# The last stage's two quantisings in one chain, its rounding constants on ScalarE, its residual on TensorE; one table set named ahead of the second attention

## What was changed

In the second attention ScalarE names one table set, `natural_log_exp_and_others`, ahead of the loop. The feed-forward is written anew as `ffn2`, unrolled over its 16 pairs. Hidden rows of pair i and input rows of pair i + 2 lie side by side in one buffer of 60 blocks, and each step of the quantising runs once over both, but for the two that read different sources. The step that made the rounding constants (maximum with 1, times ROUND / 2) is replaced by a Relu on ScalarE with scale ROUND / 2 and bias -ROUND / 2; the missing ROUND / 2 is added and subtracted as the scalar of two scalar_tensor_tensor operations. VectorE makes the next pair's hidden product while ScalarE works on the constants, which ScalarE takes up after the SiLU of the pair after. TensorE adds x by a product of the identity and X in the group of the down product, ScalarE copies the sum to SBUF, and the store reads that copy. The first two pairs' inputs are quantised together.

```diff
+            nc.scalar.preload_act_table_set("natural_log_exp_and_others")
             act.wait_ge(clear, CLEARED + 1)
             cycles(act, cycle)
...
+            def normalise(parts):
...
+                own.wait()
+                nc.vector.tensor_scalar(cst[:, at].bitcast(I32), y[:, at].bitcast(I32), 0x7F800000, None, ALU.bitwise_and
+                                        ).then_inc(cst_ready, 1)
+                return at
+
+            def round_off(k, at):
+
+                dve.wait_ge(cst_kept, k + 1)
+                own.mark(nc.vector.scalar_tensor_tensor(out=grid[:, at], in0=cst[:, at], scalar=HALF, in1=y[:, at],
+                                                        op0=ALU.add, op1=ALU.add))
+                own.wait()
+                own.mark(nc.vector.scalar_tensor_tensor(out=grid[:, at], in0=grid[:, at], scalar=HALF, in1=cst[:, at],
+                                                        op0=ALU.subtract, op1=ALU.subtract))
+                own.wait()
+                wait(dve, h_turned, k - 1)
+                nc.vector.tensor_tensor(q[:, at], grid[:, at], bc(scale[:, at].unsqueeze(2), [P, at.stop - at.start, 16]), ALU.mult
+                                        ).then_inc(q_ready, 1)
...
+            for i in range(ND):
+                dve.wait_ge(hid_ready, 2 * i + 2)
+                dve.wait_ge(q_ready, i + 1)
+                parts = [(hid[:].rearrange("p t (b s) -> p (t b) s", s=16), slice(NX, NX + NH))]
+                if i + 2 < ND:
+                    parts = [(inputs(2 * i + 4, 2), slice(0, NX))] + parts
+                at = normalise(parts)
+                if i + 1 < ND:
+                    hidden(i + 1)
+                round_off(i + 1, at)
...
+            def constants(k, at):
+                act.wait_ge(cst_ready, k + 1)
+                nc.scalar.activation(cst[:, at], cst[:, at], ACT.Relu, bias=less[:], scale=HALF).then_inc(cst_kept, 1)
...
+            def keep_result(i):
+                act.wait_ge(down_made, i + 1)
+                wait(act, stored[i % 2], 16 * (i // 2))
+                nc.scalar.copy(res[i % 2][:].rearrange("p t d -> p (t d)"), PA[:, 7, 0:2 * D]).then_inc(res_kept, 1)
...
+            for i in range(ND):
+                if i + 2 < ND:
+                    keep_input(i + 2)
+                keep_hidden(i)
+                if i + 2 < ND:
+                    silu(i + 2)
+                if i + 1 < ND:
+                    constants(i + 2, slice(0 if i + 3 < ND else NX, NX + NH))
+                keep_result(i)
...
+                if i + 2 < ND:
+                    up_product(i + 2)
+                wait(pe, res_kept, i)
                 for t in range(2):
+                    pe.wait_ge(hqT_kept, 2 * i + t + 1)
+                    out = PA[:, 7, t * D:(t + 1) * D]
+                    nc.tensor.matmul(out, ident[:], X[:, 2 * i + t], start=True, stop=False)
                     for k in range(IC):
                         rows = min(P, I - k * P)
+                        last = nc.tensor.matmul(out, hqT[t][0:rows, k], dT[0:rows, k], start=False, stop=(k == IC - 1))
                 last.then_inc(down_made, 1)
```

More of the change, by code:

```diff
@@ L104, in build @@
         attention1(nc, const, X, XN, ident, identb, PA, NT, (slot, topw, slot_y, TOP))
-        ffn(nc, wT, dT, X, XN, out_d, ident, PA, NT)
+        ffn2(nc, wT, dT, X, XN, out_d, ident, PA, NT)
 class Link:
@@ L1475, with ffn2 @@
 QUANTIZE_OWN = 9
-def ffn(nc, wT, dT, X, XN, out_d, ident, PA, NT):
+def ffn2(nc, wT, dT, X, XN, out_d, ident, PA, NT):
     D = P
@@ L1483, in ffn @@
     LASTC = I - (IC - 1) * P
+    ND = NT // 2
+    NX, NH = 2 * D // 16, 2 * I // 16
+    HALF = ROUND / 2
     with phase(nc) as new_sem, ExitStack() as c:
         sb = lambda n, s, d=FP32: c.enter_context(nc.sbuf_tensor("f_" + n, s, d))
-        sem = lambda n, ahead=True: new_sem("f_" + n, ahead)
-        NB1, NB2 = 2 * D // 16, 2 * I // 16
-        xq = sb("xq", [P, 2, D]); xqT = sb("xqT", [P, 2, P])
+        sem = lambda n: new_sem("f_" + n, False)
+        hid = sb("hid", [P, 2, I])
         sg = [sb(f"sg{t}", [P, I]) for t in range(2)]
-        hid = sb("hid", [P, 2, I]); hq = sb("hq", [P, 2, I])
+        amax, scale, inv = (sb(n, [P, NX + NH]) for n in ("amax", "scale", "inv"))
+        y, cst, grid, q = (sb(n, [P, NX + NH, 16]) for n in ("y", "cst", "grid", "q"))
+        less = sb("less", [P, 1])
+        xqT = [sb(f"xqT{p}", [P, 2, P]) for p in range(2)]
@@ L1491, in ffn @@
         hqT = [sb(f"hqT{t}", [P, IC, P]) for t in range(2)]
[L1492 to L1497, removed]
@@ L1498, in ffn @@
-        stored = sem("stored")
+        res = [sb(f"res{p}", [P, 2, D]) for p in range(2)]
+        own_sem, less_ready, cst_ready, cst_kept, q_ready = (sem(n) for n in ("own", "less_ready", "cst_ready", "cst_kept", "q_ready"))
+        x_turned, xqT_kept, up_made, sg_ready, hid_ready = (sem(n) for n in ("x_turned", "xqT_kept", "up_made", "sg_ready", "hid_ready"))
+        h_turned, hqT_kept, down_made, res_kept = (sem(n) for n in ("h_turned", "hqT_kept", "down_made", "res_kept"))
+        stored = [sem(f"stored{p}") for p in range(2)]
@@ L1499, in ffn, with wait, tiles @@
         nc.all_engine_barrier()
         block = c.enter_context(nc.Block())
[L1501 to L1510, removed]
+        def wait(eng, sem, n):
+            if n > 0:
+                eng.wait_ge(sem, n)
+        def tiles(flat):
+            return flat.rearrange("p (t b) s -> p t (b s)", t=2)
         @block.vector
         def _(dve):
[L1514 to L1536, removed]
-                for t in range(2):
[L1538 to L1551, removed]
@@ new lines, in _ @@
+            own = Count(dve, own_sem)
+            def normalise(parts):
+                first, last = parts[0][1].start, parts[-1][1].stop
+                at = slice(first, last)
+                for src, b in parts:
+                    own.mark(nc.vector.tensor_reduce(amax[:, b], src, AX.X, ALU.max, apply_absolute_value=True))
+                own.wait()
+                own.mark(nc.vector.tensor_scalar(scale[:, at], amax[:, at], 1.0 / 6.0, 1e-12, ALU.mult, ALU.max))
+                own.wait()
+                own.mark(nc.vector.reciprocal(inv[:, at], scale[:, at]))
+                own.wait()
+                own.mark(nc.vector.tensor_scalar(inv[:, at], inv[:, at], 1.0 - 2.0 ** -22, None, ALU.mult))
+                own.wait()
+                for src, b in parts:
+                    own.mark(nc.vector.tensor_tensor(y[:, b], src, bc(inv[:, b].unsqueeze(2), [P, b.stop - b.start, 16]), ALU.mult))
+                own.wait()
+                nc.vector.tensor_scalar(cst[:, at].bitcast(I32), y[:, at].bitcast(I32), 0x7F800000, None, ALU.bitwise_and
+                                        ).then_inc(cst_ready, 1)
+                return at
@@ new lines, in hidden, with inputs @@
+            def hidden(i):
+                for t in range(2):
+                    dve.wait_ge(sg_ready, 2 * i + t + 1)
+                    ins = nc.vector.tensor_tensor(hid[:, t], sg[t][:], PA[:, 2 + 2 * t, 0:I], ALU.mult)
+                    ins.then_inc(hid_ready, 1)
+            def inputs(first, n):
+                return XN[:, first:first + n].rearrange("p t (b s) -> p (t b) s", s=16)
+            nc.vector.memset(less[:], -HALF).then_inc(less_ready, 1)
+            at = normalise([(inputs(0, 4), slice(0, 2 * NX))])
@@ new lines, in _ @@
+            round_off(0, at)
+            hidden(0)
+            for i in range(ND):
[8 more added lines that the diff above has]
+                round_off(i + 1, at)
@@ new lines, in _, with keep_input, silu, keep_hidden @@
+        @block.scalar
+        def _(act):
+            def constants(k, at):
+                act.wait_ge(cst_ready, k + 1)
+                nc.scalar.activation(cst[:, at], cst[:, at], ACT.Relu, bias=less[:], scale=HALF).then_inc(cst_kept, 1)
+            def keep_input(i):
+                if i >= 2:
+                    act.wait_ge(x_turned, i)
+                    act.wait_ge(up_made, 2 * (i - 2) + 2)
+                else:
+                    act.wait_ge(x_turned, 1)
+                o = 2 * P * i if i < 2 else 0
+                nc.scalar.copy(xqT[i % 2][:].rearrange("p t q -> p (t q)"), PA[:, 0, o:o + 2 * P]).then_inc(xqT_kept, 1)
+            def silu(i):
+                for t in range(2):
+                    act.wait_ge(up_made, 2 * i + t + 1)
+                    wait(act, hid_ready, 2 * i - 1 + t)
+                    nc.scalar.activation(sg[t][:], PA[:, 1 + 2 * t, 0:I], ACT.Silu).then_inc(sg_ready, 1)
+            def keep_hidden(i):
+                act.wait_ge(h_turned, i + 1)
+                wait(act, down_made, i)
+                for t in range(2):
+                    nc.scalar.copy(hqT[t][:, 0:IC - 1], PA[:, 5 + t, 0:(IC - 1) * P].rearrange("p (c q) -> p c q", q=P))
+                    nc.scalar.copy(hqT[t][0:LASTC, IC - 1], PA[0:LASTC, 5 + t, (IC - 1) * P:IC * P]).then_inc(hqT_kept, 1)
+            def keep_result(i):
```

(56 more changed lines are left out.)

## The program it belongs to

```python
def fp4_quant_dequant(x):              # blocks of 16 along the last dimension
    xb = x.reshape(shape[:-1] + (shape[-1] // BLOCK, BLOCK))
    scale = jnp.maximum(jnp.max(jnp.abs(xb), axis=-1, keepdims=True) / 6.0, 1e-12)
    xn = xb / scale
    idx = jnp.searchsorted(_MID, jnp.abs(xn))
    return (_GRID[idx] * jnp.sign(xn) * scale).reshape(shape)

def fp4_linear(x, w):
    return jnp.einsum('bsk,nk->bsn', fp4_quant_dequant(x), fp4_quant_dequant(w))

# feed-forward of the second layer, H, I = 128, 352
gate, y = fp4_linear(xn, w_gate), fp4_linear(xn, w_up)
h = jax.nn.silu(gate) * y
x = x + attention + fp4_linear(h, w_down)
```

## Baseline

| what | value |
|---|---|
| median of 3 runs | 1052.66 us (1050.91 to 1060.65) |
| the profiled execution, its time | 1059.87 us |
| the profiled execution, its span | 1058.2 us |
| VectorE / TensorE / ScalarE busy | 783.9 / 771.5 / 603.0 us |
| ScalarE busy, 720 to 760 us (second attention) | 36.57 of 40 us |
| VectorE busy, 720 to 760 us | 31.81 of 40 us |
| TensorE busy, 720 to 760 us, granted clock | 34.61 of 40 us, 1.00 |
| VectorE busy, 990 to 1000 us (feed-forward) | 9.79 of 10 us |
| ScalarE busy, 990 to 1000 us | 2.18 of 10 us |
| TensorE busy, 990 to 1000 us, granted clock | 6.80 of 10 us, 0.83 |
| table loads at L1240 and at L1242 | 36 of 1283 ns each |

### Its profile

The page is one execution under the profiler, slowest core; times in us unless marked ns, Lnnn a source line. Parts: engine busy times, 40 slices in busy tenths (PEclk is TensorE's granted clock), DMA queues, the critical chain, the costliest instruction groups (busy, mean ns, idle before and its releaser), DMA issues. The chain is left out here.

```text
span 1058.2 us, 28427 instructions
## 1 busy us (share of the span) xinstructions
PE 771.5 (73%) x9088; PEld 624.9 (59%) x9089; DVE 783.9 (74%) x1518; ACT 603.0 (57%) x1641; POOL 337.5 (32%) x349
## 2 busy tenths in 40 slices
PE   4980889898988878927112788898888995676674
PEld 3860889898888878917001455565555553454453
DVE  7469999997887947071554678777787654999996
ACT  4360676676677656620045799999999963222221
POOL 3048888887700000000165535354450000000000
PEclk9995999898989988967555799999999998888888
DMA  9702677676756755500111101111010000000000
GB/s 317 301 30 85 172 215 200 183 223 196 215 160 183 203 166 154 168 11 1 41 45 35 38 23 38 28 31 35 25 38 5 3 3 2 5 15 11 14 15 21
DMA packets 90552, 96.66 MB, mean 91 GB/s; under 512 B 12658, under 2 KB 63410, under 8 KB 90418
## 3 DMA queue, kind: packets, MB, share of 16 engines
q10 hardware_dynamic: 20736, 37.76, 12.8%
q1 hardware_dynamic: 61490, 40.40, 12.5%
q0 software_dynamic: 8192, 16.79, 5.2%
HBM read 65.54 MB, written 29.36 MB: 90 GB/s over the span
## 5 line engine op out<-in xcount | busy, mean ns | idle before, releaser
L349 POOL DMA_INDIRECT slot_x<-X,slot x128 | 188.2, 1470 | 88.2 <-DVEq L739 46.3
L605 ACT ACTIVATE z_hid<-banks,z_b1T 128x128 f32<-128x128 f32 x576 | 165.2, 372 | 55.2 <-PE banks L481 50.9
L492 PE MATMUL banks<-z_w2T,z_hid 128*128 x1152 | 166.3, 290 | 31.2 <-ACT z_hid L605 30.7
L481 PE MATMUL banks<-z_xT,z_w1s 128*128 128x128 f32 x1152 | 160.0, 284 | 21.2 <-ACT z_xT L590 20.8
L492 PEld LDWEIGHTS banks<-z_w2T,z_hid 128*128 128x128 f32 x1152 | 149.1, 202 | 36.5 <-issue 35.5
L481 PEld LDWEIGHTS banks<-z_xT,z_w1s 128*128 128x128 f32 x1152 | 148.2, 201 | 21.7 <-ACT z_xT L590 21.2
L1076 POOL DMA_INDIRECT a_rows<-slot_y,slot x128 | 122.1, 954 | 56.0 <-issue 34.9
L1294 DVE TENSOR_REDUCE a_mx<-banks 128x4 f32<-128x512 f32 x128 | 79.5, 683 | 63.6 <-PE banks L1109 63.6
L834 DVE TENSOR_TENSOR XN<-z_S,z_V 128x2048 f32<-128x2048 f32 x16 | 36.0, 2288 | 72.0 <-ACT z_S L564 72.0
L1248 ACT ACTIVATE a_PT<-banks 128x512 f32<-128x512 f32 x128 | 65.4, 595 | 15.4 <-PE banks L1129 15.4
L1182 PE MATMUL banks<-c_wqkv,a_xT 128*128 128x384 f32 x64 | 32.9, 600 | 49.8 <-issue 45.3
(11 more groups left out here) (268 smaller groups left out, 1768.2 us busy)
## 6 DMA issues: line engine op xcount, KB each, us to landing
z_w1s<-in_w1T ACTq DMA_DIRECT2D x144, 256.0 KB
slot_x<-z_yo SPq DMA_DIRECT2D x18, 512.0 KB, 9.6
z_xin<-slot_x SPq DMA_DIRECT2D x144, 64.0 KB, 2.7
slot_y<-z_yo SPq DMA_DIRECT2D x144, 64.0 KB
z_w2T<-in_w2T SPq DMA_DIRECT2D x4, 1024.0 KB, 15.6
XN<-in_L_attn_x SPq DMA_DIRECT2D x4, 512.0 KB, 6.1
slot_x<-X,slot POOLq DMA_INDIRECT x128
X<-in_L_attn_x SPq DMA_DIRECT2D x4, 512.0 KB, 7.9
```

The source lines that it names most:

```text
L349: nc.gpsimd.indirect_dma_start(out=slot_x, out_offset=bass.IndirectOffsetOnAxis(ap=slot[:, t, k:k + 1].bitcast(U32), axis=0), in_=X[:, t], ...
L481: last = nc.tensor.matmul(PA[:, j % 2, f * P:(f + 1) * P], w1s[:, j % NWB, f * P:(f + 1) * P], xT[:, j // 2 % 2, (j % 2) * P:(j % 2 + 1) * ...
L492: last = nc.tensor.matmul(PA[:, 3 + u % 2, (j % 2) * D:(j % 2 + 1) * D], hid[:, j % 2, f * P:(f + 1) * P], w2T[:, bass.ds(e, 1), f * D:(f ...
L605: last = nc.scalar.activation(hid[:, j % 2, f * P:(f + 1) * P], PA[:, j % 2, f * P:(f + 1) * P], ACT.Gelu, bias=b1T[:, bass.ds(e, 1), f:f ...
```

## On the chip

Change in run time: +0.91%.

The changed kernel takes 1063.03 us (median of 4 runs, 1060.55 to 1068.84) against 1053.84 us before (4 runs, 1050.91 to 1060.65): a ratio of 1.0091, 95% interval 1.0054 to 1.0128. It is slower by about 9 us. The two profiled executions have nearly the same span, 1058.7 us after and 1058.2 before, but the first layer, which the change does not touch, ended 7.6 us earlier in the trace after (497.0 against 504.6 us). So the stages are compared by themselves.

What follows compares the result with a forecast made beforehand. It took VectorE and TensorE to help close ScalarE's attention turn, and VectorE, over 90% busy, to pace the last stage. 1052.7 less 10 (attention) less 6 (last stage: 18.3 - 3 - 9) gave 1037 us, range 1020 to 1053.

Steps and rivals of the forecast that it cites:

- The attention, forecast at 10 us: Second attention: of 2.56 us off ScalarE, about 0.25 us a turn, 7 us over 28 turns, plus 3 in the last turns.
- 18.3 us off VectorE, with the merging neutral: Last stage: rounding constants, 11.7 us, and addition of x, 6.6 us, leave VectorE; merging gains about what lost interleaving costs.
- The constants outlast the hidden product that covers them by 0.2 us: Last stage: ScalarE's constants run some 0.2 us a pair longer than the hidden product, 3 us in all.
- The clock: slow in five or six of 16 pairs, 1.7 us each, 9 us: Last stage: constants stand behind SiLU and up product; VectorE waits some 1.7 us where that is slow, 9 us in all.
- The strongest way to a slower time: Last stage: lower clock throughout, 27 us of waits against 15 gained, attention gives nothing, 1065 us; slower had chance 0.08.

## Looking back

### Why the prediction was wrong

The main cause of the slower time: the change moved the next pair's hidden product, and the rounding constants, to the middle of VectorE's chain. Both stand behind SiLU and so need an up product whose inputs are the rows that the chain's previous round has just quantised: it can start only when the chain's new round starts. TensorE has then been idle for 3.33 us, its granted clock falls to 0.50 as it begins, and in pair after pair the transposes and about half of the up product run at 1.2 GHz. VectorE waits 1.35 us of each 10.23 us. With TensorE kept busy by products that nobody reads, the clock stayed at 1.00, the pair took 8.99 us and the kernel 1046.14 us; with the constants back on VectorE and the hidden product after the rounding, the clock still fell, VectorE waited for nothing, and the kernel took 1049.6 us. Each of these two kernels takes away one half of the cause, the slow clock or the place in the chain, and either is below the 1053 us of before; the change as it stands is at 1063. Neither is clearly below the 1047.04 us of the kernel before with the table set alone.

Of the forecast's sum two steps failed, both in the last stage, which was to gain 6 us and lost 14.5: the saving on VectorE that it counted in full, and the number of pairs that meet the slow clock. Point by point:

- **The attention, forecast at 10 us.** Right in kind, the size somewhat too large. The forecast said that the turn is closed by VectorE's maxima and centring and by TensorE, so that of 2.56 us of loads little would come back. The table set alone took the kernel from 1053.06 to 1047.04 us and the attention from 289.7 to 282.1 us. The 36 loads at either line, 92 us of ScalarE's time, are gone, and their time became idleness: ScalarE was busy for 24.42 of the 40 us from 720 on, after 36.57, while VectorE's work there stayed at 32. Of the 6.5 us in the changed kernel's trace, 4.3 came in the last eight of the 31 turns, where 3 were forecast, and some 2 in the others, where 7 were.
- **18.3 us off VectorE, with the merging neutral; less 3 us for the constants, 15.3 us.** This step failed, and by the most. With the clock held from 910 us on, the last stage took 181.5 us against 181.4 before: nothing was left of the 15.3, and the slow clock, which the forecast counted apart, had hardly a part in that. The constants and the addition of x took 0.63 and 0.33 us of a pair by the distances of starts, 0.96 together, or 15 us in 16 pairs. The merging, put at nothing, took back about a third of that on balance: with the clock held the pair was 8.99 us, of which VectorE waited 0.30, so its chain was 8.69 us where it had been 9.34, 0.65 us shorter. Two alternating additions over 256 and 704 elements took 1.14 us from start to start, the merged one over 960 takes 1.19; the two reciprocals 0.46, now 0.56; the two reductions, which are still two, 1.13, now 1.24, as the next step needs both. The wait of 0.30 us took some 4 us, 3 of them forecast. The start and the end of the stage, which the forecast left out, took most of the rest: 3.4 and 1.0 us, and 1.2 us ahead of the first maximum. The first four tiles' inputs go through together, and in the changed kernel VectorE waits 4.88 us for the first SiLU.
- **The constants outlast the hidden product that covers them by 0.2 us.** The wait was 0.46 us at the lower clock and 0.30 us with the clock held. A small miss.
- **The clock: slow in five or six of 16 pairs, 1.7 us each, 9 us.** This step failed too, and it is the one that made the kernel slower than before. The mechanism was named: constants behind SiLU, SiLU behind the up product, VectorE waits where TensorE is slow. A slow pair even cost less than forecast, 1.24 us (10.23 less the 8.99 with the clock held). But the number of pairs was taken from the kernel before, as if the clock and the pairs ran independently of each other. There the granted clock of 10 us stretches moved between 0.66 and 0.99: the low stretch came at other points of the pair, and in the pair from 950 to 958 us not at all. In the new ring it fell on the same work in all pairs but the first ones. Holding the clock took 16.2 us off the 15 pairs, 14.4 off the stage, where 9 were forecast.
- **The strongest way to a slower time,** every pair waiting for a slow up product, was put at 1065 us. Its mechanism is what happened; it had been given a small chance, because the slow pairs were thought to be a third. That 1063 lies so near is luck: 27 us of waits were reckoned, 15 gained and nothing from the attention, where some 14, nothing and 6.5 were measured.

Not tried, and so open: the constants or the hidden product put back alone, another order on ScalarE, for the 0.30 us of waiting that is left at a held clock, and a start of the stage without the joint quantising of four tiles.

### What to carry to other kernels

Before moving work onto another engine, or a dependent step forward in a chain, count how long ago its input was made: a slack of 0.87 us behind the slow up product and 3.84 us behind a fast one hid the slow stretch of TensorE in the kernel before, and a ring without slack made it the pace. Do not count a merged chain as neutral: here it gave back a third of what was taken off VectorE. Where TensorE idles in every turn, the mean of its granted clock over the stage does not say whose work is slow: look at the slices in which the work that others wait for runs. Work taken off the busiest engine is worth only what the others leave of it, here 6.5 to 7.6 us of 92 us of table loads.

### What the runs showed of the hardware

The clock came to be in step with the loop. In the kernel after, each 10 us of the last stage from 900 us on had a granted clock of 0.82 or 0.83, with the fall in the first slices of work after 3.33 us of idleness, for fourteen such stretches on end; in the kernel before, with nearly the same busy time of TensorE (96 us from 900 to 1050, against 101), the stretches lay between 0.66 and 0.99. It took some pairs to get there: from one maximum of hidden rows to the next, the first pairs took 9.00, 9.89, 10.07 and 10.15 us, and from the sixth to the thirteenth they took 10.22 to 10.24. Why the clock keeps step in the one kernel and wanders in the other, no run here shows. The Trainium skill, "TensorE: Matmul & The Clock Gate", section "HAM oscillation — how this bites in real kernels", describes a kernel whose clock falls to the lower level again in every turn of a loop because of the idle gap, there a wait for a transfer, that comes before it; the traces here agree, 0.50 to 1.00 and back in every pair, and 1.00 from 910 us on when 16 products fill the gap.

Fewer and longer operations were not faster on VectorE. The Trainium skill, "VectorE: DVE Perf Modes", section "Rules for kernel authors", advises to "Minimize op *count*, not sems" for chained operations. Here most of the quantising's pairs of alternating, independent operations became single ones over the same elements, and the steps grew, start to start: 1.14 to 1.19 us for the additions, 0.46 to 0.56 us for the reciprocals. With two jobs alternating, one operation starts before the other has ended (884 and 417 ns in the mean take 1.14 us together and not 1.30); in a single chain, in which each operation needs the one ahead, none does (1.16 us each, 1.19 from start to start). With the constants put back on VectorE and the hidden product behind the rounding, the merged chain's pair took 9.36 us against 9.34 before, although the addition of x, 0.33 us, was off it. For a chain of this kind the measurement decides, and against the rule.
